# Graph attention and sum on one core: a second accumulator bank for the fourth block, and transposes and projections in pieces

## What was changed

Block 3 gets a second bank too (`PAIRED` = 4), `aux[3]`, in groups 1 to 7. That bank held the transposed features and the projections of the group before. They now go to the columns of the accumulator banks that lie behind the two sums: the transposed block b to columns 258 to 385 of `acc[b]`, its projection to the same columns of `aux[b]`; for the last group they stay in `aux[3]`. TensorE transposes one block behind each block of chunk 2 (before: all four behind chunk 1) and projects one behind each block of chunk 4 (before: four behind chunk 2). ScalarE copies the transposed blocks one by one (before: in one copy), still between the keys of chunks 4 and 5, and centres behind the keys of chunk 7 (before: ahead of them). VectorE adds the projections one by one behind the split of chunk 5 (before: chunk 4), and makes the low part of `h2` behind the split of chunk 7 (before: chunk 6). TensorE waits in chunk 3 until each transposed block is read, and in chunk 5 until each projection is.

```diff
--- before.py
+++ after.py
@@ -70,7 +70,8 @@
 KACT = 3
 SUMS = (2, 10, 13, 16, 19, 22, 25, 28, 32)
 LATE = (NJ - NT * NB) // 4
-PAIRED = NB - 1
+PAIRED = NB
+TURN_IN, PROJECT_IN = 2, 4
 BIG = 2.0 ** 90
 
 
@@ -226,6 +227,17 @@
 
             return XAB[:, :].bitcast(U8)[:, m * NJ * IG:(m + 1) * NJ * IG]
 
+        def turned_at(g, b):
+
+            if isinstance(g, int) and g == NG - 1:
+                return aux[3][:, b * P:(b + 1) * P]
+            return acc[b][:, 2 * W:2 * W + P]
+
+        def projected_at(g, b):
+            if isinstance(g, int) and g == NG - 1:
+                return aux[3][:, b * F:(b + 1) * F]
+            return aux[b][:, 2 * W:2 * W + F]
+
         block = ctx.enter_context(nc.Block())
 
 
@@ -387,8 +399,9 @@
                       scale=Es[:, NJ + g * NB + b:NJ + g * NB + b + 1]).then_inc(v_high, 1)
 
             def turned(g):
-                act.wait_ge(u_turned, g + 1)
-                a(uT[:, :], aux[3][:, :], ACT.Copy).then_inc(ut_here, 1)
+                for b in range(NB):
+                    act.wait_ge(u_turned, g * NB + (NB if g == NG - 1 else b + 1))
+                    a(uT[:, b * P:(b + 1) * P], turned_at(g, b), ACT.Copy).then_inc(ut_here, 1)
 
             def centred(g):
                 act.wait_ge(devs_made, 2 * g + 2)
@@ -451,11 +464,10 @@
                 for b in range(NB):
                     high_part(g - 1, b)
                 for c in range(2, NCH):
+                    if c == TURN_IN + 3:
+                        turned(g - 1)
                     keys(g, c)
-                    if c == 4:
-                        turned(g - 1)
-                    if c == 6:
-                        centred(g - 1)
+                centred(g - 1)
 
             act.wait_ge(row_made, NT)
             for g in range(1, NG):
@@ -649,17 +661,17 @@
                 dv.reciprocal(rv[:, :], uw[:, :, F]).then_inc(dve_epi, 1)
 
             def residual(g):
-                dve.wait_ge(att_made, g + 1)
                 dve.wait_ge(dve_epi, g * EPI + 2)
                 for b in range(NB):
+                    last = isinstance(g, int) and g == NG - 1
+                    dve.wait_ge(att_made, g * NB + (NB if last else b + 1))
                     xb = x[:, ds(g * IG + b * F, F)]
-                    last = dv.scalar_tensor_tensor(xb, aux[3][:, b * F:(b + 1) * F], rv[:, b:b + 1], xb,
-                                                  ALU.mult, ALU.add)
-                last.then_inc(x1_made, 1)
+                    dv.scalar_tensor_tensor(xb, projected_at(g, b), rv[:, b:b + 1], xb,
+                                            ALU.mult, ALU.add).then_inc(x1_made, 1)
                 if isinstance(g, int):
-                    dve.wait_ge(x1_made, g + 1)
+                    dve.wait_ge(x1_made, g * NB + NB)
                 else:
-                    wait_next(dve, x1_made, x1_due, 1)
+                    wait_next(dve, x1_made, x1_due, NB)
                 for b in range(NB):
                     last = dv.bn_stats(gst[:, b * 6:(b + 1) * 6], x[:, ds(g * IG + b * F, F)])
                 last.then_inc(dve_epi, 1)
@@ -717,11 +729,12 @@
                 split(g, 0, t, late)
                 gather(g - 1, [0], paired)
                 gather(g - 1, [1], paired)
+                if not paired:
+                    dve.wait_ge(lone_summed, 1)
+                    dv.tensor_copy(lone[:, 0:F], aux[3][:, 0:F]).then_inc(lone_made, 1)
                 gather(g - 1, [2, 3], paired)
                 split(g, 1, t + 1, late)
                 if not paired:
-                    dve.wait_ge(lone_summed, 1)
-                    dv.tensor_copy(lone[:, 0:F], aux[3][:, 0:F]).then_inc(lone_made, 1)
                     dve.wait_ge(lone_made, 1)
                 complete(g - 1, paired)
                 for c in range(2, NCH):
@@ -731,9 +744,9 @@
                             dve.wait_ge(row_here, 16)
                         keys(g + 1, 0, t + NCH)
                     split(g, c, t + c, late)
-                    if c == 4:
+                    if c == PROJECT_IN + 1:
                         residual(g - 1)
-                    if c == 6:
+                    if c == NCH - 1:
                         low_normal(g - 1)
                     if isinstance(g, int) and g == 1 and 2 <= c < 6:
                         late_scores(c - 2)
@@ -745,7 +758,7 @@
                         dv.transpose(si_squares[:, :], s_cols[:, 0:NJ]).then_inc(si_squared, 1)
 
             def loop_from(g):
-                dve.reg_mov(x1_due, g)
+                dve.reg_mov(x1_due, g * NB)
                 dve.reg_mov(stats_due, g * EPI)
 
             group(1)
@@ -786,6 +799,10 @@
             pe.reg_mov(chunks_due, NCH + 1)
             banks_due = pe.alloc_register("banks_due")
             pe.reg_mov(banks_due, 1)
+            turned_due = pe.alloc_register("turned_due")
+            pe.reg_mov(turned_due, 1)
+            read_due = pe.alloc_register("read_due")
+            pe.reg_mov(read_due, 1)
 
             def sum_hn(lo, hi):
                 for j in range(lo, hi):
@@ -862,9 +879,13 @@
                 if isinstance(t, int):
                     pe.wait_ge(xab_made, 2 * c + 2)
                 for b in range(NB):
-                    if c == 0:
-                        if not isinstance(t, int):
+                    if not isinstance(t, int):
+                        if c == 0:
                             wait_next(pe, u_made, banks_due, 1)
+                        if c == TURN_IN + 1:
+                            wait_next(pe, ut_here, turned_due, 1)
+                        if c == PROJECT_IN + 1:
+                            wait_next(pe, x1_made, read_due, 1)
                     for k in range(CJ):
                         j = c * CJ + k
                         first, end = j == 0, j == NJ - 1
@@ -882,6 +903,13 @@
                         last = mm(acc[b][:, 2 * W:3 * W], dn, XB[:, j, 1, :], start=False, stop=end,
                                   skip_group_check=True)
                     last.then_inc(block_summed, 1)
+                    if not isinstance(t, int):
+                        if c == TURN_IN:
+                            if b == 0:
+                                pe.wait_ge(u_whole, g)
+                            turn(g - 1, b, False)
+                        if c == PROJECT_IN:
+                            project(g - 1, b, False)
 
             def first_chunk():
                 pe.wait_ge(f_cols, 1)
@@ -903,18 +931,13 @@
                                       start=False, stop=False, skip_group_check=True)
                     last.then_inc(block_summed, 1)
 
-            def turn(g):
-                pe.wait_ge(u_whole, g + 1)
-                for b in range(NB):
-                    last = nc.tensor.transpose(aux[3][:, b * P:(b + 1) * P], u[:, b * W:b * W + F], ident[:, :])
-                last.then_inc(u_turned, 1)
-
-            def project(g):
-                pe.wait_ge(ut_here, g + 1)
-                for b in range(NB):
-                    last = mm(aux[3][:, b * F:(b + 1) * F], uT[:, b * P:(b + 1) * P], w0t[:, :],
-                              start=True, stop=True, skip_group_check=True)
-                last.then_inc(att_made, 1)
+            def turn(g, b, fresh):
+                mm(turned_at(g, b), u[:, b * W:b * W + F], ident[:, :], is_transpose=True,
+                   start=fresh, stop=True, skip_group_check=True).then_inc(u_turned, 1)
+
+            def project(g, b, fresh):
+                mm(projected_at(g, b), uT[:, b * P:(b + 1) * P], w0t[:, :],
+                   start=fresh, stop=True, skip_group_check=True).then_inc(att_made, 1)
 
             first_chunk()
             row(2)
@@ -925,10 +948,6 @@
             with pe.Fori(1, NG) as g:
                 for c in range(NCH):
                     chunk(g, c, g * NCH + c)
-                    if c == 1:
-                        turn(g - 1)
-                    if c == 2:
-                        project(g - 1)
 
 
 
@@ -967,9 +986,13 @@
                         pe.wait_ge(h2_made, j // NB + 1)
                     aggregate(r, j)
                     if r == 0 and j == 7:
-                        turn(NG - 1)
+                        pe.wait_ge(u_whole, NG)
+                        for b in range(NB):
+                            turn(NG - 1, b, True)
                     if r == 0 and j == 15:
-                        project(NG - 1)
+                        pe.wait_ge(ut_here, NG * NB)
+                        for b in range(NB):
+                            project(NG - 1, b, True)
             pe.wait_ge(h2_made, NG)
             for r in range(2):
                 for j in range(NJ - NB, NJ):
```

## The computation

```
h = relu(layernorm(x))                      # x: 4096 x 128 f32
hp = h @ W0.T                               # first layer: graph attention
e = leaky_relu(hp @ a1 + (hp @ a2).T, 0.2)  # 4096 x 4096
att = softmax(where(adj > 0, e, -9e15), axis=1)
x = x + att @ hp
h = relu(layernorm(x))                      # second layer
x = x + relu(((adj * adj) @ h) @ W1 + b1)   # adj: 0 or 1
```

## Baseline

| what | value |
|---|---|
| median of 3 runs | 396.55 us (394.64 to 398.0) |
| profiled execution, its own time | 396.51 us |
| span of its profile | 394.6 us |
| PE busy | 384.1 us (97%) |
| DVE busy | 226.3 us (57%) |
| ACT busy | 201.1 us (51%) |
| POOL busy | 74.8 us (19%) |
| granted TensorE clock | 1.0 of full speed |

### Its profile

The page is one execution under the profiler, slowest core; times in us unless marked ns, Lnnn a source line. Parts: engine busy times, 40 slices in busy tenths (PEclk is TensorE's granted clock), DMA queues, the critical chain, the costliest instruction groups (busy, mean ns, idle before and its releaser), DMA issues.

```text
span 394.6 us, 8575 instructions
## 1 busy us (share of the span) xinstructions
PE 384.1 (97%) x3334; PEld 305.5 (77%) x3334; DVE 226.3 (57%) x733; ACT 201.1 (51%) x437; POOL 74.8 (19%) x141
## 2 busy tenths in 40 slices
PE   3999999999999999999999999999999999999996
PEld 2989999988988988988988988987544554554596
DVE  5987988897777777777777777774210310110112
ACT  4999995667677667667667667642100000000000
POOL 3952210047050060021131130020342000000000
PEclk9999999999999999999999999999999999999999
DMA  7799999504999969403868865000099992000000
GB/s 239 59 108 107 108 107 108 52 2 134 107 107 107 106 61 107 45 0 31 76 60 77 76 57 50 0 0 2 3 103 108 125 126 45 27 23 6 27 28 28
DMA packets 15127, 27.05 MB, mean 69 GB/s; under 512 B 1920, under 2 KB 2816, under 8 KB 14976
## 3 DMA queue, kind: packets, MB, share of 16 engines
q0 software_dynamic: 11792, 22.30, 56.1%
q1 hardware_dynamic: 3024, 4.39, 3.3%
q10 hardware_dynamic: 288, 0.07, 0.1%
HBM read 87.56 MB, written 2.11 MB: 227 GB/s over the span
## 4 chain that ended last, share of the span: by engine, by line
PE 95%; DVE 3%; DMA 1%; issue 0%; SPq 0%; ACT 0%
PE acc L874 28%; PE aux L957 28%; PE aux L877 19%; PE acc L882 5%; PE acc L880 5%; PE aux L792 2%; PE acc L940 2%; PE aux L915 2%; DMA x<-x_dram 1%; DVE M L514 1%; PE aux L909 1%; PE acc L893 1%; PE aux L822 1%; DVE st L498 1%; PE acc L809 1%; PE acc L902 0%
## 5 line engine op out<-in xcount | busy, mean ns | idle before, releaser
L874 PE MATMUL acc<-XAB,pos 128*128 128x258 f16 x1008 | 225.0, 273 | 0.0
L877 PE MATMUL aux<-XAB,neg 128*128 128x258 f16 x672 | 151.0, 272 | 0.0
L376 ACT ACTIVATE key<-s_row,bsj 128x512 fp8e4<-128x512 f32 x192 | 123.7, 710 | 33.4 <-DVE neg L611 33.2
L874 PEld LDWEIGHTS acc<-XAB,pos 128*128 128x128 fp8e4 x1008 | 98.4, 98 | 9.2
L957 PE MATMUL aux<-M,h 128*128 128x512 fp8e4 x384 | 84.2, 379 | 0.0
L882 PE MATMUL acc<-XAB,neg 128*128 128x129 f16 x336 | 74.9, 223 | 0.0
L880 PE MATMUL acc<-XAB,neg 128*128 128x129 f16 x336 | 73.7, 219 | 0.0
L877 PEld LDWEIGHTS aux<-XAB,neg 128*128 128x128 fp8e4 x672 | 65.4, 97 | 8.0
L957 PEld LDWEIGHTS aux<-M,h 128*128 128x128 f16 x384 | 37.5, 98 | 43.5
L604 DVE TENSOR_TENSOR pos<-M,key 128x512 uint32<-128x512 uint32 x64 | 44.3, 692 | 44.6 <-PE acc L882 32.9
L773 DVE TENSOR_TENSOR tt<-acc,b 128x128 f32<-128x128 f32 x32 | 7.2, 283 | 90.6 <-PE acc L940 90.6
(11 more groups left out here) (103 smaller groups left out, 319.5 us busy)
## 6 DMA issues: line engine op xcount, KB each, us to landing
M<-adj_dram POOLq DMA_DIRECT2D x64, 256.0 KB, 13.0
XAB<-adj_dram POOLq DMA_DIRECT2D x16, 256.0 KB, 19.9
x<-x_dram SPq DMA_DIRECT2D x8, 256.0 KB, 4.7
out_dram<-x SPq DMA_DIRECT2D x7, 256.0 KB, 2.0
s_row<-s_dram POOLq DMA_DIRECT2D x1, 1280.0 KB, 7.0
out_dram<-x SPq DMA_DIRECT2D x1, 128.0 KB, 1.8
out_dram<-x SPq DMA_DIRECT2D x2, 64.0 KB, 1.5
w<-w_dram ACTq DMA_DIRECT2D x1, 64.0 KB, 4.1
```

What stands on the lines that cost most here:

```text
L376: last = a(key[:, o + k * IG:o + (k + 1) * IG].bitcast(F8), s_row[:, g * IG:(g + 1) * IG], ACT.Relu, bias=bsj[:, j:j + 1], scale=BIG, satu ...
L874: mm(acc[b][:, 0:2 * W], dp, XA[:, j, :, :].rearrange("p k w -> p (k w)"), start=first, stop=end, skip_group_check=True)
L877: last = mm(aux[b][:, 0:2 * W], dn, XB[:, j, :, :].rearrange("p k w -> p (k w)"), start=first, stop=end, skip_group_check=True)
```

## On the chip

The edit cost 2.2% of the run time.

The changed kernel takes 404.73 us (median of 4 runs, 404.27 to 406.7); the kernel before took 395.66 us beside it. The ratio is 1.0217, with a 95% interval of 1.0170 to 1.0264: 9.1 us slower.

What follows compares the result with a forecast made beforehand. TensorE was taken to bound the kernel, busy 97% of the span. The terms summed as 396.5 - 1 + 1 + 2.5 + 1.2 + 4.2 + 1.5 = 406 us, lowered for slack to 403.5 us, range 397 to 408.

Steps and rivals of the forecast that it cites:

- The saving of the second bank: On TensorE, the fourth block of each chunk: a second bank saves only 0.017 us x 56 = 1 us.
- Transposes and projections one at a time: On TensorE, they interrupt the stream of matmuls one at a time: 1 us allowed in all for 56 switches.
- The split for chunk 6 comes late: On VectorE, behind the last residual piece: TensorE stalls 0.35 us per group, 2.5 us over seven, 1.2 us more in group 1.
- The drain of the banks comes late: On ScalarE, behind deviations, centring and keys: TensorE stalls about 0.7 us at each of six group boundaries, 4.2 us.
- Later gathers and the wider sum: Ahead of chunk 2, with the wider sum of the halves: perhaps 0.25 us of delay, 1.5 us in six groups.
- The deduction of 2.5 us for slack: On the whole sum: slacks often absorb some of it, so 406 us was lowered to 403.5 us.

## Review

### Why the prediction was right

The prediction was 403.5 us, slower; measured were 404.73 us, beside 395.66 us for the kernel before. The main cause of the outcome: the change lets the last projection of a group come out at the end of chunk 4 on TensorE, and two trains of work hang on it that no longer fit before TensorE needs their results. On VectorE it is the last piece of the residual, the statistics and the split of the adjacency for chunk 6. Over GpSimd and ScalarE it is the deviations, the centring and six key rows, which come ahead of the drain of the banks for the next group. Each train makes TensorE wait nearly once per group, 5.75 us and 4.66 us in all. Putting the projections one chunk earlier and VectorE's statistics behind the next split, with the second bank and all pieces kept, took the kernel from 404.7 to 395.4 us, beside 395.2 us for the kernel before. Moving only the places in the kernel before, with its single bank, made it 410.3 us. (Below, group 5 and the like are TensorE's passes through the chunks; the epilogue of the group before runs in them.)

**The saving of the second bank is small: right, a little undersized.** In the timeline of the kernel before, a block of pairs of 129 columns took 0.90 us and one with 258 columns 0.883 us, so that 1 us was forecast for 56 of them. In the traces a chunk took 3.52 us with the bank and 3.55 us without, about 1.4 us over 56 chunks. In these rows 2 x 129 columns stream nearly as long as 258: 258 columns take 110 ns and 129 columns 55 to 60 ns from start to start, at a granted clock of 1.0. The Trainium skill's page "TensorE: Matmul & The Clock Gate", section "Back-to-back issue gap", gives N / 2.4 + 2.5 ns for an isolated matmul at the full clock, by which 258 columns take 110 ns and 129 take 56 ns; this stream comes out so too. For a sustained stream of weight loads and matmuls that section of the Trainium skill gives about 81 ns at 128 columns; here, where every third matmul has 258 columns, those of 129 columns took 55 to 60 ns, and the measurement decides.

**Transposes and projections one at a time cost 1 us: wrong, they cost nothing.** That term was an allowance for 56 interruptions of the stream, with no row behind it. A lone projection takes 205.82 - 205.60 = 0.22 us of the stream; in the bunch of four they took 0.94 us, 0.235 us each. A lone transpose takes 0.11 us, as in the bunch. With the banks, TensorE's work shrank by 0.25 us per group, 1.7 us in all, where the sum had zero. This is the one term of the sum with the wrong sign.

**The split for chunk 6 comes late: right mechanism, undersized.** Forecast were 0.35 us per group and 1.2 us more in group 1, 3.7 us in all. Measured were 0.40 to 1.00 us, and 1.51 us in group 1 as forecast, 5.75 us in all. In group 5 VectorE began the last piece 206.13 - 205.82 = 0.31 us into chunk 5 (0.2 had been taken), needed 3.75 us to the end of the split at 209.88 (3.63 had been taken), and TensorE began 0.13 us behind that (nothing had been taken): 4.19 us, of which a chunk covers 3.53. A stall is the small difference of two long times, and 0.1 us left out three times nearly doubled it.

**The drain of the banks comes late: right in mechanism, near in size.** The chain was forecast as deviations 4.27 us behind the last piece, 2.5 us of centring, 3.77 us of keys, and nearly 1 us for drain and gather of block 0. In group 5 it was 210.81 - 206.13 = 4.68 us, 2.5 us, 3.7 us, and 218.23 - 216.98 = 1.25 us to TensorE's next matmul. Forecast were 0.7 us at each of six group starts, 4.2 us; measured 0.71 to 1.18 us at five and nothing at the start of group 2, 4.66 us. (In group 1 the deviations came 84.45 - 80.79 = 3.66 us behind the last piece, and TensorE had already lost 1.51 us ahead of chunk 6.) With the projections one chunk earlier this stall was gone from every group, while centring kept its place in ScalarE's program and all eight reads of the drain were made.

**Later gathers and the wider sum delay chunk 2: right.** Forecast 1.5 us, measured 1.07 us. The sum of the halves takes 0.69 us instead of 0.56 us. The kernel with one bank and the late places has no stall ahead of chunk 2, and all four kernels with the second bank have one (0.08 to 0.25 us in nearly every group): this cost goes with the bank. How it divides between the wider sum and the later gathers is not shown.

**The deduction of 2.5 us for slack was unfounded.** The terms summed to 406 us, 9.4 us above the 396.55 us then known for the kernel before, and were lowered to 403.5 us, 7 us above it, with no row for it; 9.1 us were measured. The terms as measured, 11.48 us of stalls less 1.7 us of saved work, make 9.8 us, and from group 1's start to the last transposes the traces differ by 9.7 us. The sum of the terms came near because the missed saving (1.7 us) and the undersized first stall (2.1 us) nearly cancel, which is luck. The forecast of 403.5 us came near the measured time in part because the kernel before measured 0.9 us less beside the change. Slack absorbed nothing beyond what the terms had in them.

**Stalls are not independent.** The prediction took the second stall as what is left after the first has put TensorE back. With one VectorE operation of 0.46 us, the key row for chunk 6, moved out of the first train, the stalls ahead of chunk 6 fell by 3.2 us, those at the group starts rose by 2.2 us, and the kernel gained only about 1 us (403.64 us). ScalarE's train hangs on the last projection, so TensorE only reaches its second wait sooner.

**Why each read has to wait for its turn.** In this kernel TensorE waits in chunks 3 and 5 until a bank's free columns are read. The Trainium skill's page "PSUM — Partial Sum Buffer", section "PSUM bank collisions raise a hardware error", states that two engines which access one bank in the same 32 partitions at the same time raise an error, at disjoint columns too. No run here shows it. By that rule shared banks with the projections at their old place, all four just ahead of chunk 3, would make TensorE wait at once for the first read; no run has that combination, so its cost is open. The waits in chunks 3 and 5 cost nothing here: no wait of TensorE on the copies of the transposed blocks or on the residual in groups 1 to 7 is among those of its profile.

The uneven sizes can be read too, though not why the steps behind them took longer. The first stall was 1.00 us in group 2 and 0.76 us in groups 3 and 4; VectorE's aggregation of the statistics took 0.63 us in group 2 and 0.38 us in the others. The second grew from 0.71 us (start of group 5) to 1.18 us (start of group 6): centring began 4.32 us behind the last piece in group 4 and 4.68 us in group 5, and TensorE's own delay before it was 0.10 us smaller (0.76 and 0.66 us). GpSimd's rows show the first part, in group 4 and in group 5:

```profile
177.38 0.19 POOL L295 TENSOR_SCALAR gnm<-gmv 128x4 f32<-128x4 f32 x1
177.65 1.65 POOL L297 TENSOR_TENSOR grs<-gve,half 128x4 f32<-128x4 f32 x1
...
208.48 0.72 POOL L295 TENSOR_SCALAR gnm<-gmv 128x4 f32<-128x4 f32 x1
209.28 1.49 POOL L297 TENSOR_TENSOR grs<-gve,half 128x4 f32<-128x4 f32 x1
```

The same small operation took 0.72 us instead of 0.19 us; what slowed it stays open.

### What to carry to other kernels

When a piece of work is moved to a later place in one engine's program, count from the moment its result comes out through every train that hangs on it, on each engine, to the next point where the bottleneck engine needs the result; the bottleneck's own count of instructions says nothing of it. Here TensorE had 224 fewer matmuls and 1.7 us less work, and the two stalls behind the later place cost 5.75 + 4.66 = 10.4 us. Work that nobody needs soon (statistics) belongs behind work that the bottleneck waits for (the next split). And when two stalls in a loop hang on the same event, shortening the first can lengthen the second (here 2.2 of 3.2 us came back): shift the event itself.

### What the runs showed of the hardware

f32 matmuls of 128 columns dropped singly into a stream of f16 ones cost no more than in a bunch: a projection took 0.22 us of the stream alone and 0.235 us in a bunch of four, with the granted clock at full speed in both. From the end of VectorE's split (209.88) to TensorE's first matmul of the chunk (210.01) it took 0.13 us, and from the start of a projection to VectorE's use of it 206.13 - 205.60 = 0.53 us, of which 0.22 us are its share of the stream. Pairs of 129 f16 columns, each with its own weight load, ran at 55 to 60 ns from start to start, and 258 columns at 110 ns. GpSimd's power of minus one half over 128 x 4 numbers took 1.5 us (1.0 to 1.7), the longest step between the statistics and the centring.
